# New slot tables for a kernel that weaves attention and expert layers into a deformable convolution

## The edit

Only the tables change. The preparation tables shift by up to three slots (columns from slot 11 instead of 9, turns from 29 instead of 26). Attention and router steps move from slots 3 to 34 to slots 3 to 41: normalised tiles are turned two slots after they are normalised, the four logits steps lie in slots 16 to 19, slots 20 and 30 hold no TensorE step, and ScalarE's `std2` now stands ahead of its `xt`. The row numbers move from slot 30 to 37. The sort goes from 8 slots (31 to 38) to 12 (38 to 49), the load of the sorted rows from slot 39 to 50, the turns from 40 to 42 to 54 to 56 (they stood one slot after the load, now four), the tiles from 43 to 66 to 57 to 80, the picks from 8 slots (67 to 74) to 12 (82 to 93), the adds from 75 to 79 to 94 to 98. So the last tile, the picks and the adds of an image now run in the first 19 slots of the next image, and for image 2 in the tail.

```diff
-TURN_PREP = tuple((26 + h, TURN + h) for h in range(TURN_STEPS))
+TURN_PREP = tuple((29 + h, TURN + h) for h in range(TURN_STEPS))
...
-PE_STEPS = {6: ("turn_tn",), 7: ("xpT0",), 8: ("xpT1",), 9: ("temps",), 10: ("xp0",), 12: ("xp1",),
-            14: ("logits0",), 15: ("logits1",), 16: ("logits2",), 17: ("logits3",), 18: ("turn_e0",),
-            19: ("turn_e1",), 20: ("sums",), 21: ("M",), 22: ("out",), 26: ("turn_xt",), 27: ("router",),
-            30: ("ranks",), 31: ("turn_gate",), 32: ("b2",)}
+PE_STEPS = {7: ("turn_tn",), 8: ("xpT0",), 9: ("xpT1",), 10: ("temps",), 11: ("xp0",), 13: ("xp1",),
+            16: ("logits0",), 17: ("logits1",), 18: ("logits2",), 19: ("logits3",), 21: ("turn_e0",),
+            22: ("turn_e1",), 23: ("sums",), 24: ("M",), 25: ("out",), 31: ("turn_xt",), 32: ("router",),
+            37: ("ranks",), 38: ("turn_gate",), 39: ("b2",)}
...
+DVE_STEPS = {3: ("stats",), 5: ("normalise",), 7: ("bout",), 10: ("temps",), 11: ("recip0",), 12: ("xp0",),
+             13: ("recip1",), 14: ("xp1",), 16: ("logits0",), 17: ("logits1", "max0"), 18: ("logits2",),
+             19: ("logits3", "max1"), 22: ("norms",), 23: ("bdE",), 25: ("add",), 26: ("stats1",),
+             28: ("normalise1",), 30: ("stats2",), 32: ("top",), 33: ("normalise2",), 35: ("gates",), 37: ("rows",),
+             38: ("columns0",), 39: ("b2",), 40: ("columns1",), 41: ("columns2",)}
-WEIGHT_SLOT = 31
-SORT_SLOT, SORT_SLOTS = 31, 8
-ROW_SLOT = 39
-TURN_ROWS_SLOTS = (40, 40, 41, 41, 42, 42)
-TILE_SLOTS = tuple(range(43, 67))
-PICK_SLOT, PICK_SLOTS = 67, 8
-ADD_SLOT, ADD_SLOTS = 75, 5
+WEIGHT_SLOT = 38
+SORT_SLOT, SORT_SLOTS = 38, 12
+ROW_SLOT = 50
+TURN_ROWS_SLOTS = (54, 54, 55, 55, 56, 56)
+TILE_SLOTS = tuple(range(57, 81))
+PICK_SLOT, PICK_SLOTS = 82, 12
+ADD_SLOT, ADD_SLOTS = 94, 5
```

More of the change, by code:

```diff
@@ L62 @@
 PREP_SLOTS = 22
-COLUMN_SLOTS = tuple(range(9, 9 + COLUMN_STEPS))
+COLUMN_SLOTS = tuple(range(11, 11 + COLUMN_STEPS))
 COLUMN, TURN, SCALE = 4, 30, 40
-TURN_PREP = tuple((26 + h, TURN + h) for h in range(TURN_STEPS))
[L66 to L69, removed]
-            + tuple((COLUMN_SLOTS[c], COLUMN + c) for c in range(COLUMN_STEPS))
-            + ((20, SCALE), (21, 21), (22, 22), (23, 16), (24, 19), (25, 23)))
@@ L72 @@
-SP_PREP = ((19, 11), (30, 12))
-TURN_SLOT = 5
-PE_STEPS = {6: ("turn_tn",), 7: ("xpT0",), 8: ("xpT1",), 9: ("temps",), 10: ("xp0",), 12: ("xp1",),
-            14: ("logits0",), 15: ("logits1",), 16: ("logits2",), 17: ("logits3",), 18: ("turn_e0",),
-            19: ("turn_e1",), 20: ("sums",), 21: ("M",), 22: ("out",), 26: ("turn_xt",), 27: ("router",),
-            30: ("ranks",), 31: ("turn_gate",), 32: ("b2",)}
-ACT_STEPS = {4: ("std",), 6: ("tnT",), 7: ("xpT0",), 8: ("xpT1",), 14: ("logits0",), 15: ("logits1",),
-             16: ("logits2", "exp0"), 17: ("logits3",), 18: ("exp1", "e0"), 19: ("e1",), 21: ("M",), 24: ("std1",),
-             26: ("xt",), 27: ("std2",), 28: ("exp",), 31: ("gateT",)}
@@ L82 @@
-DVE_STEPS = {3: ("stats",), 5: ("normalise",), 6: ("bout",), 9: ("temps",), 10: ("recip0",), 11: ("xp0",),
[4 rows of a table removed]
-WEIGHT_SLOT = 31
-SORT_SLOT, SORT_SLOTS = 31, 8
-ROW_SLOT = 39
-TURN_ROWS_SLOTS = (40, 40, 41, 41, 42, 42)
-TILE_SLOTS = tuple(range(43, 67))
-PICK_SLOT, PICK_SLOTS = 67, 8
-ADD_SLOT, ADD_SLOTS = 75, 5
+TURN_PREP = tuple((29 + h, TURN + h) for h in range(TURN_STEPS))
+PE_PREP = ((0, 0), (4, 2), (6, 3)) + tuple((COLUMN_SLOTS[c], COLUMN + c) for c in range(COLUMN_STEPS)) + TURN_PREP
+ACT_PREP = (((0, 0), (6, 3)) + tuple((COLUMN_SLOTS[c], COLUMN + c) for c in range(1, NT))
+            + ((21, SCALE), (25, 27)) + TURN_PREP)
@@ new lines @@
+DVE_PREP = (((1, 1), (4, 2), (7, 3), (8, 20), (9, 15))
+            + tuple((COLUMN_SLOTS[c], COLUMN + c) for c in range(COLUMN_STEPS))
+            + ((22, SCALE), (23, 21), (24, 22), (25, 16), (26, 19), (27, 23)))
+SP_PREP = ((21, 11), (33, 12))
+TURN_SLOT = 8
+PE_STEPS = {7: ("turn_tn",), 8: ("xpT0",), 9: ("xpT1",), 10: ("temps",), 11: ("xp0",), 13: ("xp1",),
+            16: ("logits0",), 17: ("logits1",), 18: ("logits2",), 19: ("logits3",), 21: ("turn_e0",),
+            22: ("turn_e1",), 23: ("sums",), 24: ("M",), 25: ("out",), 31: ("turn_xt",), 32: ("router",),
+            37: ("ranks",), 38: ("turn_gate",), 39: ("b2",)}
@@ new lines @@
+ACT_STEPS = {4: ("std",), 7: ("tnT",), 8: ("xpT0",), 9: ("xpT1",), 16: ("logits0",), 17: ("logits1",),
+             18: ("logits2", "exp0"), 19: ("logits3",), 20: ("exp1",), 21: ("e0",), 22: ("e1",), 24: ("M",),
+             27: ("std1",), 31: ("std2", "xt"), 34: ("exp",), 38: ("gateT",)}
+DVE_STEPS = {3: ("stats",), 5: ("normalise",), 7: ("bout",), 10: ("temps",), 11: ("recip0",), 12: ("xp0",),
[4 rows of a table added]
+WEIGHT_SLOT = 38
+SORT_SLOT, SORT_SLOTS = 38, 12
+ROW_SLOT = 50
+TURN_ROWS_SLOTS = (54, 54, 55, 55, 56, 56)
```

## The computation

```python
x = x + conv(group_norm(x))      # deformable convolution: 8 groups x 9 points, bilinear samples
t = t + attention(layer_norm(t)) # slice attention, 8 heads x 32 slices, adaptive temperature
t = t + ffn(layer_norm(t))       # router, softmax, top 2 of 8 experts, GELU, 128 -> 512 -> 128
```

## Baseline

| | us |
|---|---|
| median of 3 runs (lowest, highest) | 1554.92 (1553.04, 1561.95) |
| the profiled execution | 1555.86 |
| its span, first to last instruction | 1553.8 |
| mean granted TensorE clock | 0.814 of full speed |

### Profiler output for the unedited kernel

The page is one execution under the profiler, slowest core; times in us unless marked ns, Lnnn a source line. Parts: engine busy times, 40 slices in busy tenths (PEclk is TensorE's granted clock), DMA queues, the critical chain, the costliest instruction groups (busy, mean ns, idle before and its releaser), DMA issues. The chain is left out here.

```text
span 1553.8 us, 50687 instructions
## 1 busy us (share of the span) xinstructions
PE 1052.0 (68%) x22444; PEld 845.8 (54%) x22444; DVE 936.9 (60%) x1715; ACT 693.2 (45%) x1315; POOL 689.1 (44%) x640
## 2 busy tenths in 40 slices
PE   3596858568672899468672898378763897475291
PEld 2565646454562787344562787354653786335291
DVE  5868777786665545576675655676774557444321
ACT  2655546455532566335442665345431666022050
POOL 1765545564337334844337344744345446200403
PEclk9697969689965999779975999588976999666596
DMA  6220213110003254110013353110022362000751
GB/s 159 70 49 20 80 24 86 32 62 20 20 23 110 86 159 122 47 33 21 20 41 99 96 171 96 43 34 20 20 80 61 102 183 84 27 0 1 228 177 52
DMA packets 150522, 111.09 MB, mean 71 GB/s; under 512 B 44009, under 2 KB 131874, under 8 KB 149794
## 3 DMA queue, kind: packets, MB, share of 16 engines
q1 hardware_dynamic: 146210, 99.47, 22.9%
q0 software_dynamic: 4096, 8.40, 1.8%
HBM read 84.17 MB, written 23.66 MB: 69 GB/s over the span
## 5 line engine op out<-in xcount | busy, mean ns | idle before, releaser
L1491 DVE COPY asb<-ps 128x960 f32<-128x960 f32 (+1 forms) x320 | 321.7, 1011 | 210.9 <-PE ps L807 137.3
L682 POOL TENSOR_TENSOR ysb<-ysb,rw 128x576 f32<-128x576 f32 x300 | 342.1, 1161 | 233.7 <-DVE ysb L1483 233.7
L791 PE MATMUL ps<-xsb,ysb 64*64 64x96 f32 x11008 | 338.0, 275 | 131.2 <-DVE asb L1491 85.1
L791 PEld LDWEIGHTS ps<-xsb,ysb 64*64 64x64 f32 x11008 | 284.7, 153 | 196.8 <-issue 118.9
L1178 ACT ACTIVATE xsb<-xsb,pick 128x576 f32<-128x576 f32 (+1 forms) x480 | 337.8, 753 | 5.2
L671 POOL TENSOR_TENSOR ysb<-rw,count 128x576 f32<-128x576 f32 (+1 forms) x150 | 174.9, 1166 | 354.4 <-PE ps L791 353.6
L1187 ACT ACTIVATE osp<-ps 128x258 f32<-128x258 f32 x128 | 43.0, 444 | 395.4 <-PE ps L807 395.4
L807 PE MATMUL ps<-asb,vd 32*32 32x258 f32 x8192 | 183.0, 389 | 16.7 <-issue 13.9
L807 PEld LDWEIGHTS ps<-asb,vd 32*32 32x32 f32 x8192 | 121.6, 103 | 67.0 <-issue 34.1
L1253 ACT ACTIVATE region<-ps,b_col 128x128 f32<-128x128 f32 x368 | 104.9, 371 | 95.0 <-PE ps L1036 94.9
L1472 DVE TENSOR_TENSOR xsb<-rw,count 128x576 f32<-128x576 f32 (+1 forms) x150 | 138.0, 920 | 0.0
(11 more groups left out here) (231 smaller groups left out, 1185.6 us busy)
## 6 DMA issues: line engine op xcount, KB each, us to landing
ring<-in_L_ffn_W SPq DMA_DIRECT2D x154, 256.0 KB, 3.2
vd<-group_values SPq DMA_DIRECT2D x128, 128.0 KB, 2.7
asb<-in_L_ffn_W SPq DMA_DIRECT2D x30, 256.0 KB, 4.4
set_rows<-ring SPq DMA_DIRECT2D x4, 1376.0 KB, 6.6
rw<-set_rows SPq DMA_DIRECT2D x30, 172.0 KB, 2.4
group_values<-region SPq DMA_DIRECT2D x32, 128.0 KB, 3.6
region<-sorted_rows SPq DMA_DIRECT2D x8, 512.0 KB, 5.0
expert_rows<-region SPq DMA_DIRECT2D x8, 512.0 KB, 4.7
```

The source lines that it names most:

```text
L682: pl.tensor_tensor(ysb[:, ch % DEPTH, 0:sets, u, :], ysb[:, ch % DEPTH, 0:sets, NU - 1, :], rows_of(ig)[:, 2 + u, first:first + sets].rear ...
L791: last = pe.matmul(ps[64 * j:64 * j + 64, bank + i, NV * GRID * q:NV * GRID * (q + 1)], ysb[rows, ch % DEPTH, col, :, :].rearrange("p u y ...
L1491: dve.tensor_copy(asb[:, :, :, first:first + m].rearrange("p x i m -> p i x m"), ps[:, bank:bank + 2, 0:GRID * m].rearrange("p i (m x) -> ...
```

## On the chip

The edit saved 6.8% of the run time.

The changed kernel took **1449.74 us** (median of 10 runs, 1442.43 to 1453.82) against 1554.28 us for the kernel before (median of 10 runs, 1548.55 to 1561.95): a ratio of 0.9317, interval 0.9293 to 0.9341. It is faster by some 105 us, where the forecast of 1421 us meant 134.

What follows compares the result with a forecast made beforehand. It took waiting in order, not a full engine, to bound images 1 to 3. Image 1 -54, image 2 -44, image 3 -34, image 0 -4 and tail +2 made -134: 1421 us, range 1390 to 1450 (chance 0.60).

Steps and rivals of the forecast that it cites:

- B: Stretch from the row numbers to the first turn of sorted rows: 55 us, ends 47 and 65, against 50.9 before.
- C: The turns of the sorted rows: lose their contraction slot, 11.7 us against 20.3 before.
- D: The expert tiles: three contraction slots instead of two, 95.5 us against 87.3 before.
- A: Attention and router from slot 0 until the row numbers are written: 121.6 us before; over 145 would show the forecast wrong.
- A's extra slots: Seven more convolution slots within A, one with a contraction: +9 us, ends 0 and 21.
- Picks and adds beside A: Picks and adds beside the next image's attention, images 2 and 3: 6 us each, ends 0 and 20.
- Image 0 and the tail: Image 0's preparation with wider gaps: -4 us; the tail, with late picks and `std2` ahead of `xt`: +2.
- The sum: Whole kernel: image 1 -54, image 2 -44, image 3 -34, with image 0 and tail together -134, giving 1421 us.
- The port: Rival: GpSimd's copies stretch VectorE's distance steps beside the attention: up to 1486 us, middle 1460; chance 0.16.
- The wait only moves: Rival: sorted rows as late at slot 54 as at slot 40 before, B at 65: 1451 us; chance 0.10.
- Extra slots not covered: Rival: A at +21 us and the wait for picks at 20: 1485 us; chance 0.07.
- Adds in line: Rival: next image's attention waits at slot 14 for late picks; slower from 67 us lateness, 1581 at 80; chance 0.03.

Runs made afterwards that it cites:

- run 1: Changed kernel with all 16 adds of an image in slot 100 (next image's slot 20, beside a contraction): 1427.88 us, 0.9196 to the kernel before.
- run 7: Changed kernel with attention and router in the old slots, all behind them seven slots earlier, adds in the next image's slot 10: 1456.22 us.
- run 2: Changed kernel with the adds of images 0 and 1 made on one column of 128: 1443.42 us, 0.9284 to the kernel before.
- run 3: Changed kernel with all 16 adds in slot 97 (next image's slot 17), among the logits steps: 1433.0 us, 0.9237 to the kernel before.
- run 4: Changed kernel with unused matmuls on TensorE ahead of the logits in images 2 and 3: 26 narrow ones 1435.95 us, 6 wide ones 1451.6 us.
- run 8: Kernel before with only the new preparation tables of image 0: 1541.98 us, 0.9959 to the kernel before.
- run 9: run 1 with the sort over 8 slots instead of 12 and the load of sorted rows at slot 46: 1432.26 us, 0.9251 to the kernel before.
- run 10: run 1 with the turns of the sorted rows one slot later (55 to 57): 1428.21 us, 0.9217 to the kernel before.
- its repetition: run 1 once more, unchanged, on the same chip as run 10: 1431.73 us, 0.9212 to the kernel before.
- run 6: Kernel before with only the picks (12 slots from 82) and adds (from 94) moved into the next image: 1502.41 us, 0.9677.

## Review

### Why the prediction was right in most steps, and where it failed

- **B.** Forecast 55 us, measured 56.7, 54.6 and 54.7, and in image 2 it went as the text had it: five scatters ahead of the convolution step that waits for the products (785.72, idle 2.11 us), eleven and four chunks after it, the last scatter done 48.2 us after the row numbers (766.3 to 814.5). A wait of under 5 us stayed, as said, but not for the reason given: in images 1 and 2 the load starts 0.02 us after the last scatter has landed (507.03 after 507.01, 816.34 after 816.32), while SyncE had issued its other loads, which stand behind the contraction, 1.1 and 0.7 us earlier; in image 3 it starts 0.4 us after. So it is the end of the sort that keeps this wait, hardly SyncE's order.
- **C and D.** Up to the first matmul of a tile C took 12.8 us in image 1 and 13.3 in image 2 (the window above ends 0.5 before it) for 11.7, and D 95.8 in image 1 for 95.5. In image 2 D took 101.2: two tiles waited for their expert weights (1.84 us in the row at 862.17) and their slots, 63 and 73, took 6.1 and 6.2 us. These slots differ like that from run to run, so of the 6 us nothing is put down to the change.
- **A's extra slots.** Forecast +9, measured +9.0 (image 1, 324.5 to 454.9, against 121.4 before), and 9.3 between runs 1 and 7. The parts came near as well: in image 1 2.5 us more up to the first logits matmul, 2.0 less from there to the end of the step `out`, and 8.5 more behind it, where the prediction had 1 more, 1 less, 7 more and 2 for hand-overs.
- **Picks and adds beside A: the step that failed.** Forecast 6 us for each of two images, measured 15.7 and 14.8 (146.1 and 145.2 less 130.4); so A was over 145 us, one of the prediction's own signs of being wrong. The wait for the picks came as forecast, 3.4 for 3. Wrong was "the ten in the logits slots lie in waits for ScalarE, so 3 more are paid": the three of slot 17 do, the seven of slots 16 and 18 stand ahead of VectorE's own part of a logits step, and GpSimd's copies stretch them. In all the adds cost 9.0 us for the 3. The sum had no term for TensorE's lower clock level, which costs 3.8. That the adds are long beside GpSimd's copies, and not by their work, is shown by runs 2 and 3, that they hold the logits steps by the rows and run 4. For the clock, rows show that the logits pairs run at the lower level, and run 1 that it mostly goes when the adds go; **why the clock stays low there is open**. Idle time just ahead is not needed for it (run 4), nor are the adds (image 1 of run 3).
- **Image 0 and the tail.** -5.8 and -0.5 for -4 and +2. The preparation tables alone gave 7 us (run 8).
- **The sum.** Image 1 missed by 2.6 us, image 2 by 16.0, image 3 by 8.1; image 0 and the tail give 4.3 back. That is 22.4; with 0.9 by which 1421 was rounded down it is the 23.3 between 1444.29 and 1421. The median, 1449.74, lies a quarter of a us inside the 1390 to 1450 of the forecast; with one step that far off, that it does is luck.
- **The rivals.** *The port* was priced on the distance steps, of which only two of twelve stretch in slots 2 to 13 of image 2 (1.35 and 4.01 us); it came true on the adds. The picks took 1.13 us in the mean and 1.85 at most there, against 0.96 to 1.02 of a scatter before. *The wait only moves*: no, what stays of it is worth nothing (runs 9 and 10). *Extra slots not covered*: half covered, as the parts gave. *Adds in line*: the wait at slot 14 stayed at 3.4 us and less, yet the logits did stand behind adds, for the adds' own length and not for late picks.

By parts, the turns later gave 37 us, the picks moved 50, the preparation 7, the gaps in the attention 27 to 35: 121 to 129, where run 1 and its repetition are 122 to 125 below the kernel before. This near agreement is partly luck: the 50 of run 6 are what is left after the cost of adds among the logits (slots 14 to 18 are 11 us longer in image 2 than in image 1), which run 1 does not pay, so without it the parts would sum to more than the whole. The changed kernel has 105, since some 16 to 19 go back to the adds.

### What to carry to other kernels

Where engines run hand-written orders, a wait is cheapest with independent work between the issue and the use: count the slots between a load and its first reader, and move filler work from stretches that an engine bounds into stretches that a chain of engines bounds. A step that is moved brings its operands' ports with it: before an elementwise step on two SBUF operands goes into a chain, look at what GpSimd does beside it, and put it where its engine would wait anyway: the adds behind a logits step's VectorE part were free, those ahead of it were paid in full. A wait that the list still names is worth removing only if the slot behind it does not grow by as much.

### What the runs showed of the hardware that was not expected

- Three adds of one column, which take 0.46 us alone, took 2.44 and 3.02 us where they met GpSimd's copies, nearly as long as the full-width ones (2.67 and 3.30).
- TensorE was busy 20.8 of 23.3 us in the logits stretch of image 2 at a granted clock of 0.50; behind 7.3 us of narrow or 5.4 us of wide matmuls the stretch still ran at 0.50 to 0.60. The same steps ran at 1.00 in image 1.
